# Attention divided with tokens in the free dimension: sums placed by DMA, inverted once a block, multiplied on GpSimd; products behind every fourth unit

## The chip, the cores and the metric

One NeuronCore of a Trainium2 chip runs the whole program. TensorE (PE in the profile) does matrix products into PSUM, VectorE (DVE) and ScalarE (ACT) read PSUM and SBUF, GpSimd (POOL) works on SBUF, and SyncE (SP) issues most DMAs. Each engine runs its own instructions strictly in their order and waits on semaphores. The metric is the device time of one execution in microseconds; lower is better.

## What is computed

A transformer block on x of shape (2, 1024, 128), with modulation from a small condition c, attention of 16 heads of 8 channels, and 16 experts of which each token uses 4:

```
mod = (silu(c) @ wmod).reshape(2, 6, 1, -1)            # sa, ca, ga, sb, cb, gb
h = layernorm(x) * (1 + ca) + sa
q, k, v = h @ Wq.T + bq, h @ Wk.T + bk, h @ Wv.T + bv  # split in 16 heads of 8
q, k = apply_rope(q), apply_rope(k)
attn = softmax(q k^T / sqrt(8)); o = attn v
x = x + ga * (o @ Wo.T + bo)
h = layernorm(x) * (1 + cb) + sb
probs = softmax(h @ router_w + router_b); combine = top 4, renormalised
x = x + gb * sum_e combine_e * (gelu(h @ w1_e + b1_e) @ w2_e + b2_e)
```

## The kernel before

The 2048 tokens are four blocks (NBLK) of 512 queries (TB). The attention stage has sixteen steps (NSTEP): step n takes block n // 4 and a group of four heads (HG = 4, NG = 4). A step has 32 units (UNITS); a unit is one score matmul of 128 keys by 512 queries (`score`, L1294) and one exponential of it on ScalarE (L810, `act_step`). Scores go to three banks in turn (`bank_e`).

The softmax's shift is computed a step ahead. `max_tile` (L1284, TensorE) makes 128 queries by 1024 keys in one of two double banks (`bank_m`), and `maxima` (L1013, VectorE) reduces it to the negated maxima. There are 16 such tiles a step. `tiles_by` spreads them over the units; the first ten belong to step n + 1, the last six to step n + 2 (SKEW = 6). In between, `turn_shift` (L1019, L1021, L1024) cuts the maxima in two bf16 parts and transposes them, and SyncE's `bring_shift` sends them through DRAM into two rows of `Qs`. TensorE waits for them before the first score of the next step.

The values side is `products` (L1307): for each of eight groups of keys, four matmuls (one per head, 32 rows of `bank_o` each) add V times the exponentials. V is staged in `Vs`, whose ninth column of a head is one, so that row 8 of a head's 32 rows holds the softmax's sum. `PV_AT` and `PV_BEFORE` say behind which unit each group stands, one table for each of three phases (n % 3); the last two groups of a step stand in the next step. Then, in the next step, ScalarE copies `bank_o` to `oT` (L817, after unit OUT_AFTER = 6), TensorE transposes it back into `bank_o` with tokens on partitions (`turn_sums`, L1314, at SUMS_AT), and VectorE takes the reciprocal of the 16 sums a partition (L1031) and multiplies (L1033, `divide`), into `attn`. The next products into `bank_o` wait for that.

At the end of step 14 (`ending`, CHAIN_IN) TensorE transposes blocks 0 to 2 of `attn` (`turn_attention`, L1320), VectorE copies them to `attnT` (L1146), and TensorE multiplies with Wo (`out_product`, L1328); VectorE adds the residual (`add_rows`), takes statistics and normalises. The last step (`last_pe_step`, in pairs of scores, LAST_ORDER) carries the transposes of the normalised rows, the products and the router (L1341) of blocks 0 to 2. Block 3 is finished inside the first expert passes. The expert stage has 64 passes of two 128-wide chunks.

GpSimd stages V (`stage_v`, L678) and cuts the expert weights in two parts (`cut_weights`) step by step. SyncE stages queries and keys two steps ahead, brings the shift, and stores and loads weights.

## Time and profile before

| what | value |
|---|---|
| median of three runs | 612.78 us (609.28 to 617.03) |
| the profiled execution | 614.09 us, its span 612.0 us |
| mean granted TensorE clock | 0.942 of full speed |
| TensorE busy | 553.2 us (90%) |
| VectorE busy | 539.4 us (88%) |
| ScalarE busy | 462.6 us (76%) |
| GpSimd busy | 97.1 us (16%) |

The span runs from the first instruction to the last; the device's own time has some 2 us around it. The projections take the first 60 us, the attention stage runs from there to about 405 us and the experts to the end. Busy spans of matmuls are modelled and overlap a little. The rows that matter here are those of one engine in order of time, with the idle time before each in brackets and what ended it.

### The profile page before, as it was taken

The numbers are of one execution on the slowest core, as the hardware profiler recorded it, in microseconds if no ns is written. First come the engines' busy times: TensorE is split into PE (matmuls) and PEld (weight loads), VectorE is DVE, ScalarE is ACT, GpSimd is POOL, SyncE is SP. The second block draws the span as 40 slices with busy tenths as digits, with TensorE's granted clock in tenths as the row PEclk, the third lists the DMA queues.
The fourth block names the chain that finished last, engine by engine and source line by source line (L and its number), as shares of the span: only waits on it lengthen the run. The fifth ranks groups of instructions, "written<-read, shape, count | busy, mean of one in ns | idle before, by whom it ended". The sixth has DMA issues, their size and how long they took to land.

```text
span 612.0 us, 9869 instructions
## 1 busy us (share of the span) xinstructions
PE 553.2 (90%) x3099; PEld 254.7 (42%) x3099; DVE 539.4 (88%) x820; ACT 462.6 (76%) x815; POOL 97.1 (16%) x135
## 2 busy tenths in 40 slices
PE   4775899799999999999999999988899999999996
PEld 3342122122222222122222223435676788888884
DVE  7699889979999999899999995669794999999996
ACT  1531578578888888788888884677875899999995
POOL 2661220210222062102210231100000000000000
PEclk9877599799999998899999988899998999999999
DMA  6389041232343124213431343013244544545322
GB/s 196 81 195 303 19 105 54 54 91 46 76 104 99 51 63 107 81 38 92 106 92 47 72 150 130 0 29 122 70 68 142 186 143 128 165 135 162 99 87 69
DMA packets 52952, 62.11 MB, mean 101 GB/s; under 512 B 7276, under 2 KB 34684, under 8 KB 52904
## 3 DMA queue, kind: packets, MB, share of 16 engines
q1 hardware_dynamic: 50456, 58.37, 35.1%
q10 hardware_dynamic: 2448, 3.15, 1.4%
q8 instruction: 24, 0.39, 0.3%
q14 instruction: 24, 0.20, 0.1%
HBM read 45.46 MB, written 15.99 MB: 100 GB/s over the span
## 4 chain that ended last, share of the span: by engine, by line
PE 45%; DVE 38%; ACT 9%; issue 3%; DMA 2%; POOL 1%; SPq 1%; ACTq 0%; DVEq 0%; POOLq 0%
DVE neg_max L1013 18%; PE bank_o L1307 17%; DVE g_sb L1193 11%; PE bank_e L1294 9%; PE bank_m L1284 6%; ACT g_hi L883 5%; DVE g_lo L1201 5%; PE bank_m L1253 2%; ACT prob L810 2%; DMA cb<-comb_rows 1%; PE bank_m L1452 1%; PE bank_e L1465 1%; PE bank_e L1462 1%; PE bank_m L1453 1%; PE bank_m L1454 1%
## 5 line engine op out<-in xcount | busy, mean ns | idle before, releaser
L1013 DVE TENSOR_REDUCE neg_max<-bank_m 128x1 f32<-128x1024 f32 x256 | 295.7, 1213 | 20.4 <-PE bank_m L1284 19.4
L810 ACT ACTIVATE prob<-bank_e 128x512 f32<-128x512 f32 x480 | 251.0, 605 | 76.7 <-PE bank_e L1294 76.0
L1284 PE MATMUL bank_m<-Ks,Qs 48*128 48x512 bf16 x512 | 141.9, 414 | 24.7 <-DVE neg_max L1013 22.2
L1294 PE MATMUL bank_e<-Qs,Ks 50*128 50x512 bf16 x480 | 146.5, 402 | 5.3 <-ACT prob L810 4.4
L1307 PE MATMUL bank_o<-prob,Vs 128*32 128x512 f32 x1024 | 142.2, 629 | 1.8 <-ACT prob L810 1.3
L1294 PEld LDWEIGHTS bank_e<-Qs,Ks 50*128 50x128 bf16 x480 | 36.9, 95 | 155.3 <-ACT prob L810 133.6
L1193 DVE TENSOR_TENSOR g_sb<-g_sb,cb 128x512 f32<-128x512 f32 x128 | 83.2, 691 | 13.8 <-ACT g_sb L874 7.1
L883 ACT CAST g_hi<-g_sb 128x512 fp32r<-128x512 f32 x128 | 78.4, 623 | 19.4 <-DVE g_sb L1193 13.7
L874 ACT ACTIVATE g_sb<-bank_m,bias 128x512 f32<-128x512 f32 x128 | 85.8, 688 | 5.9 <-PE bank_m L1454 5.9
L1201 DVE TENSOR_TENSOR g_lo<-g_sb,g_hi 128x512 fp32r<-128x512 f32 x128 | 83.1, 690 | 5.8 <-ACT g_hi L883 0.7
L482 POOL TENSOR_TENSOR high_w<-raw_w,ones_w 128x256 fp32r<-128x256 f32 x32 | 20.0, 626 | 257.5 <-DMA raw_w<-in_w 257.5
L1452 PE MATMUL bank_m<-h_hi,w_hi 128*128 128x512 f32 x128 | 51.2, 400 | 0.9 <-DVE h_lo L1083 0.9
L1284 PEld LDWEIGHTS bank_m<-Ks,Qs 48*128 48x128 bf16 x512 | 28.3, 95 | 53.5 <-DVE neg_max L1013 43.0
L1453 PE MATMUL bank_m<-h_lo,w_hi 128*128 128x512 f32 x128 | 50.4, 394 | 0.0
L1454 PE MATMUL bank_m<-h_hi,w_lo 128*128 128x512 f32 x128 | 50.4, 394 | 0.0
L1462 PE MATMUL bank_e<-g_hi,w_hi 128*128 128x512 f32 x96 | 38.6, 402 | 4.6 <-ACT g_hi L883 4.6
L1307 PEld LDWEIGHTS bank_o<-prob,Vs 128*32 128x32 f32 x1024 | 20.7, 110 | 51.5 <-issue 34.7
L1465 PE MATMUL bank_e<-g_lo,w_hi 128*128 128x512 f32 x96 | 38.6, 402 | 0.0
L1463 PE MATMUL bank_e<-g_hi,w_lo 128*128 128x512 f32 x96 | 38.1, 397 | 0.0
L491 POOL TENSOR_TENSOR bias<-b_sb,ones_w 128x2 f32<-128x2 f32 x16 | 7.5, 474 | 132.4 <-ACT g_sb L874 132.4
L1452 PEld LDWEIGHTS bank_m<-h_hi,w_hi 128*128 128x128 f32 x128 | 24.5, 191 | 8.5 <-issue 3.5
L1453 PEld LDWEIGHTS bank_m<-h_lo,w_hi 128*128 128x128 f32 x128 | 24.5, 191 | 4.9
(161 smaller groups left out, 460.9 us busy)
## 6 DMA issues: line engine op xcount, KB each, us to landing
cb<-comb_rows SPq DMA_DIRECT2D x64, 256.0 KB, 3.3
Qs<-q_rows SPq DMA_DIRECT2D x32, 192.0 KB, 4.1
Ks<-k_rows SPq DMA_DIRECT2D x31, 192.0 KB, 4.5
raw_w<-in_w SPq DMA_DIRECT2D x32, 128.0 KB, 2.4
high_rows<-high_w SPq DMA_DIRECT2D x16, 256.0 KB, 2.1
low_rows<-low_w SPq DMA_DIRECT2D x16, 256.0 KB, 2.5
w_hi<-high_rows SPq DMA_DIRECT2D x16, 256.0 KB, 2.7
w_lo<-low_rows SPq DMA_DIRECT2D x16, 256.0 KB, 3.0
```

The lines of the kernel that those rows point to most:

```text
L810: act.activation(prob[:, at:at + wide, :], bank_e[:, bank * TB:(bank + wide) * TB].rearrange("p (a t) -> p a t", t=TB), ACT.Exp, scale=flo ...
L874: act.activation(g_sb[:, q, c, :], bank_m[q][:, c * TB:(c + 1) * TB], ACT.Gelu, bias=bias[p][:, c:c + 1]).then_inc(gelu_ok, 1)
L883: act.copy(g_hi[:, q, c, :], g_sb[:, q, c, :]).then_inc(ghi_ok, 1)
L1013: dve.tensor_reduce(neg_max[q][:, r:r + 1], bank_m[r % 2][:, :], AX.X, ALU.max, negate=True).then_inc(max_ok, 1)
L1193: dve.tensor_tensor(g_sb[:, q, c, :], g_sb[:, q, c, :], cb[k % NCB][:, :], ALU.mult).then_inc(gc_ok, 1)
L1201: dve.tensor_tensor(g_lo[:, q, c, :], g_sb[:, q, c, :], g_hi[:, q, c, :].bitcast(F32), ALU.subtract).then_inc(glo_ok, 1)
L1284: mm = pe.matmul(bank_m[r % 2][:, half * TB:(half + 1) * TB], Qs[q][rows, hh, t * P:(t + 1) * P], Ks[q][rows, hh, :], start=True, stop=True)
L1294: pe.matmul(bank_e[:, bank * TB:(bank + 1) * TB], Ks[p][rows, hh, at * P:(at + 1) * P], Qs[p][rows, hh, :], start=True, stop=True).then_in ...
L1307: mm = pe.matmul(bank_o[hh * VW:(hh + 1) * VW, :], Vs[p][:, half * (KT // 2) + at, hh, :], prob[:, (phase * UNITS + u) % RING, :], start=( ...
L1452: pe.matmul(bank, w_hi[p][:, 0, chunk], h2_hi[:, cols], start=True, stop=False)
L1453: pe.matmul(bank, w_hi[p][:, 0, chunk], h2_lo[:, cols], start=False, stop=False)
L1454: pe.matmul(bank, w_lo[p][:, 0, chunk], h2_hi[:, cols], start=False, stop=True).then_inc(h_mm, 1)
```

## The change

The division is done with tokens in the free dimension, so nothing is transposed back in a step. `Vs` now has ones in eight columns a head, so that the sums stand in eight rows, like the outputs. ScalarE copies `bank_o` to `oT` as before (after unit 10), and SyncE then issues eight DMAs (`bring_sums`): per head, eight rows of outputs to their place in `attnT` and eight rows of sums to the same place in `den`. Once a block VectorE takes the reciprocal of `den` (128x512, `invert_sums`), and GpSimd multiplies (`divide_block`). The reciprocals of blocks 0 to 2 stand in steps 5, 9 and 13, one place ahead of the last of the sixteen maxima; that of block 3 covers 96 partitions, between the second and third `modulate_h2`. The last group of heads of block 3 is divided as before. The products stand behind every fourth unit, by one table for all phases, and three groups of a step stand in the next. GpSimd stages V for step m + 2 at step m. The loops of SyncE and GpSimd are written out.

```diff
-PV_AT = ({13: 0, 16: 1, 19: 2, 22: 3, 28: 4, 31: 5}, {14: 0, 17: 1, 20: 2, 23: 3, 26: 4, 29: 5},
-         {15: 0, 18: 1, 21: 2, 24: 3, 27: 4, 30: 5})
-PV_BEFORE = ({1: 6, 4: 7}, {2: 6, 5: 7}, {0: 6, 3: 7})
-SUMS_AT = (10, 8, 9)
-OUT_AFTER = 6
+PV_AT = {13: 0, 17: 1, 21: 2, 25: 3, 29: 4}
+PV_BEFORE = {1: 5, 4: 6, 8: 7}
+OUT_AFTER = 10
...
-CHAIN_IN = {22: (("turn", 0), ("turn", 1)), 23: (("turn", 2),), 25: (("out", 0),), 26: (("out", 1),), 28: (("out", 2),)}
+CHAIN_IN = {24: 0, 27: 1, 28: 2}
...
+        def bring_sums(sp, n):
+            block, low = n // NG, n % NG * HG * D
+            sp.wait_ge(oT_ok, n + 1)
+            for hh in range(HG):
+                place = slice(low + hh * D, low + (hh + 1) * D)
+                sp.dma_start(attnT[place, block, :], oT[hh * VW:hh * VW + D, :]).then_inc(sums_in, 16)
+                sp.dma_start(den[place, block, :], oT[hh * VW + D:hh * VW + 2 * D, :]).then_inc(sums_in, 16)
...
+            for n in range(1, NSTEP - 2):
+                stage(sp, n + 2, (n + 2) % NBUF)
+                bring_sums(sp, n - 1)
+                bring_shift(sp, n + 1, (n + 1) % NBUF)
+                store_cut(sp, n)
+                load_raw(sp, n + 1)
...
-                pool.memset(Vs[p][:, :, :, D:D + 1], 1.0).then_inc(vones_ok, 1)
+                pool.memset(Vs[p][:, :, :, D:2 * D], 1.0).then_inc(vones_ok, 1)
...
+            def divide_block(n, rows):
+                pool.wait_ge(inverse_ok, n + 1)
+                pool.tensor_tensor(attnT[0:rows, n, :], attnT[0:rows, n, :], den[0:rows, n, :], ALU.mult).then_inc(divided, 1)
...
+                later = m + NBUF - 1
+                if later < NSTEP:
+                    stage_v(later // (2 * NG), later, later % NBUF)
+                cut_weights(pool, m)
+                if m > NG and m % NG == 2:
+                    divide_block(m // NG - 1, P)
...
                         act.wait_ge(pv_mm, n * KT)
+                        wait(act, sums_in, SUMS * (n - 1))
                         act.copy(oT[:, :], bank_o[:, :]).then_inc(oT_ok, 1)
...
+            def invert_sums(n, rows):
+                dve.wait_ge(sums_in, SUMS * min((n + 1) * NG, NSTEP - 1))
+                dve.reciprocal(den[0:rows, n, :], den[0:rows, n, :]).then_inc(inverse_ok, 1)
...
-                    if r == SKEW + 4 and not first:
-                        divide(n - 1, attn_at(n - 1))
+                    if r == MAXU - 2 and n > NG and n % NG == 1:
+                        invert_sums(n // NG - 1, P)
...
-            for n in GROUPS[0]:
-                out_projection(n)
...
-            divide(NSTEP - 2, attn_at(NSTEP - 2))
+            invert_sums(NBLK - 1, (NG - 1) * HG * D)
...
-                    wait(pe, attn_ok, n)
+                    wait(pe, oT_ok, n)
...
-                    if u == SUMS_AT[p] and not first:
-                        turn_sums(n - 1)
```

On VectorE, a step before reads so (step 5; the row of eleven maxima holds six of the tiles that are two steps ahead):

```order
L1013 TENSOR_REDUCE neg_max<-bank_m 128x1 x11
L1031 RECIPROCAL rden<-bank_o 128x16
L1033 TENSOR_TENSOR attn<-bank_o,rden 128x4x32
L1013 TENSOR_REDUCE neg_max<-bank_m 128x1 x5
L1019 CAST shift_parts<-neg_max 128x16
```

The same step in the changed program:

```order
L1029 TENSOR_REDUCE neg_max<-bank_m 128x1 x15
L1045 RECIPROCAL den<-den 128x512
L1029 TENSOR_REDUCE neg_max<-bank_m 128x1
L1035 CAST shift_parts<-neg_max 128x16
```

The small reciprocal and the multiplication are gone from every step, and a wide reciprocal stands in three of them. On TensorE, the stretch dense in products of one step (scores to `bank_e`, tiles to `bank_m`, products to `bank_o`) was:

```order
L1307 MATMUL bank_o<-prob,Vs 32x512 x4
L1294 MATMUL bank_e<-Qs,Ks 128x512
L1284 MATMUL bank_m<-Ks,Qs 128x512 x2
L1294 MATMUL bank_e<-Qs,Ks 128x512 x2
L1284 MATMUL bank_m<-Ks,Qs 128x512 x2
L1307 MATMUL bank_o<-prob,Vs 32x512 x4
L1294 MATMUL bank_e<-Qs,Ks 128x512
L1284 MATMUL bank_m<-Ks,Qs 128x512 x2
L1294 MATMUL bank_e<-Qs,Ks 128x512 x2
L1307 MATMUL bank_o<-prob,Vs 32x512 x4
```

and is now:

```order
L1316 MATMUL bank_o<-prob,Vs 32x512 x4
L1303 MATMUL bank_e<-Qs,Ks 128x512 x2
L1293 MATMUL bank_m<-Ks,Qs 128x512 x2
L1303 MATMUL bank_e<-Qs,Ks 128x512 x2
L1293 MATMUL bank_m<-Ks,Qs 128x512 x2
L1316 MATMUL bank_o<-prob,Vs 32x512 x4
```

Four scores and two tiles lie between two groups, where three scores with one or two tiles lay. On VectorE behind the last maxima, the hand-over was (`h2f` is the modulated row that the router and the experts read):

```order
L1152 TENSOR_SCALAR h2f<-bank_m,mod 128x512 x2
L1031 RECIPROCAL rden<-bank_o 128x16
L1033 TENSOR_TENSOR attn<-bank_o,rden 128x4x32
L1152 TENSOR_SCALAR h2f<-bank_e,mod 128x512
L1094 TENSOR_TENSOR logit<-bank_m,rb_sb 128x64 x2
```

and is now:

```order
L1163 TENSOR_SCALAR h2f<-bank_m,mod 128x512 x2
L1045 RECIPROCAL den<-den 96x512
L1163 TENSOR_SCALAR h2f<-bank_e,mod 128x512
L1109 TENSOR_TENSOR logit<-bank_m,rb_sb 128x64 x2
```

The wide reciprocal took the place of the division of step 14's group of heads.

## Rows read from the trace of the kernel before

**Rows 1.** Costliest group: line, engine, names, shapes, count, busy us, mean ns, idle before.

```profile
L1013 DVE TENSOR_REDUCE neg_max<-bank_m 128x1 f32<-128x1024 f32 x256 | 295.7, 1213 | 20.4 <-PE bank_m L1284 19.4
```

**Rows 2.** Timeline of VectorE: start us, duration us, instruction, count, idle before.

```profile
147.60 0.17 DVE L1019 CAST shift_parts<-neg_max 128x16 bf16<-128x16 f32 x1
...
208.03 0.17 DVE L1019 CAST shift_parts<-neg_max 128x16 bf16<-128x16 f32 x1
...
208.59 8.03 DVE L1013 TENSOR_REDUCE neg_max<-bank_m 128x1 f32<-128x1024 f32 x7
...
221.46 0.24 DVE L1031 RECIPROCAL rden<-bank_o 128x16 f32<-128x16 f32 x1
...
221.95 5.74 DVE L1013 TENSOR_REDUCE neg_max<-bank_m 128x1 f32<-128x1024 f32 x5
...
270.62 0.17 DVE L1019 CAST shift_parts<-neg_max 128x16 bf16<-128x16 f32 x1
```

**Rows 3.** Windows: stretch, length, busy us per engine, granted clock, DMA share, GB/s.

```profile
147.60:208.03 60.43, 56.67 (x400) 13.95 (x396) 57.97 (x63) 51.25 (x100) 9.97 (x15) 1.00 0.33 80
208.03:270.60 62.57, 59.17 (x400) 14.10 (x396) 58.06 (x63) 51.24 (x100) 16.33 (x21) 0.95 0.32 78
100.36:127.35 26.99, 22.91 (x135) 5.29 (x131) 23.57 (x30) 17.62 (x34) 3.71 (x5) 0.81 0.24 61
...
244.00:248.00 4.00, 4.00 (x21) 0.51 (x17) 2.67 (x3) 1.86 (x4) 0.00 (x0) 0.51 0.02 4
...
364.00:368.00 4.00, 4.00 (x20) 0.73 (x16) 3.96 (x6) 3.16 (x7) 3.24 (x8) 0.50 0.75 233
```

**Rows 4.** Line L1013 from 147.6 to 208.03: whom VectorE waited for, us, times.

```profile
  PE bank_m L1284: 1.8, 5
```

**Rows 5.** Timeline of TensorE, product groups and one transposing of the sums.

```profile
202.25 1.06 PE L1307 MATMUL bank_o<-prob,Vs 128*32 128x512 f32 x8
...
204.00 1.07 PE L1307 MATMUL bank_o<-prob,Vs 128*32 128x512 f32 x8
...
205.97 1.07 PE L1307 MATMUL bank_o<-prob,Vs 128*32 128x512 f32 x8
...
219.03 0.66 PE L1314 MATMUL bank_o<-id_f,oT 128*128 128x128 f32 x4
```

**Rows 6.** Groups of VectorE by line and form: reciprocals, and a plain copy.

```profile
L1031 DVE RECIPROCAL rden<-bank_o 128x16 f32<-128x16 f32 x16 | 4.0, 247 | 2.3 <-PE bank_o L1314 2.2
L1146 DVE COPY attnT<-bank_m 128x512 f32<-128x512 f32 x3 | 2.0, 688 | 0.3 <-PE bank_m L1320 0.2
...
L1126 DVE RECIPROCAL crec<-csum 128x12 f32<-128x12 f32 x1 | 0.2, 227 | 0.0
...
L1126 DVE RECIPROCAL crec<-csum 128x4 f32<-128x4 f32 x1 | 0.2, 178 | 0.0
...
L946 DVE RECIPROCAL silu_r<-silu_d 128x2 f32<-128x2 f32 x1 | 0.2, 165 | 0.0
```

**Rows 7.** Timeline of TensorE behind the gates of step 1.

```profile
113.16 0.39 PE L1284 MATMUL bank_m<-Ks,Qs 48*128 48x512 bf16 x2 [2.98 <-DVE neg_max L1013]
```

**Rows 8.** Timeline of SyncE's queue: start us, time of the issue, line, transfer.

```profile
208.69 0.54 SPq L430 DMA_DIRECT2D shift_rows<-shift_T  x1
210.64 0.56 SPq L434 DMA_DIRECT2D Qs<-shift_rows  x2
...
214.97 0.33 SPq L409 DMA_DIRECT2D Ks<-k_rows  x1
```

**Rows 9.** Timeline of the last step: its first scores, oT's copy, third h2f, third router.

```profile
383.64 0.60 PE L1390 MATMUL bank_m<-Qs,Ks 50*128 50x512 bf16 x2
...
388.82 0.59 ACT L832 COPY oT<-bank_o 128x512 f32<-128x512 f32 x1
...
392.26 0.81 DVE L1152 TENSOR_SCALAR h2f<-bank_e,mod 128x512 f32<-128x512 f32 x1 [1.53 <-PE bank_e L1335]
...
397.24 1.07 PE L1341 MATMUL bank_e<-rw_sb,h2f 128*128 128x16 f32 x8
```

More of the change, by code:

```diff
@@ L54 @@
 LOOPS = (NSTEP - 4) // NBUF
[L58 to L62 removed]
+PV_AT = {13: 0, 17: 1, 21: 2, 25: 3, 29: 4}
+PV_BEFORE = {1: 5, 4: 6, 8: 7}
+OUT_AFTER = 10
 WS = 4
[L67 to L70 removed]
+CHAIN_IN = {24: 0, 27: 1, 28: 2}
+LAST_ORDER = {0: (("before", 5),), 1: (("before", 6),), 2: (("before", 7),), 3: (("turn", 0),), 4: (("turn", 1),),
+              5: (("route", 0),), 6: (("products", 0), ("turn", 2)), 7: (("route", 1),), 8: (("products", 1),), 9: (("route", 2),),
+              10: (("products", 2),), 11: (("products", 3),), 13: (("products", 4),), 14: (("products", 5),)}
 SUMS_PAIR = 3
@@ L356, in block_program @@
         N_STORES = 3 * (1 + 2)
-        def by_steps(eng, first, count, body):
-            lone = range(first, first + 2) if first == 0 else range(first + count - 2, first + count)
-            rest = [m for m in range(first, first + count) if m not in lone]
-            if first == 0:
-                for m in lone:
-                    body(m, m % NBUF)
-            with eng.Fori(0, len(rest) // NBUF) as i:
-                for k in range(NBUF):
-                    body(i * NBUF + (rest[0] + k), (rest[0] + k) % NBUF)
-            if first != 0:
-                for m in lone:
-                    body(m, m % NBUF)
+        SUMS = 2 * HG * 16
         def group_of(u):
@@ L574, in _ @@
             load_raw(sp, 1)
-            with sp.Fori(0, LOOPS) as i:
-                for k in range(1, 1 + NBUF):
-                    stage(sp, i * NBUF + (k + 2), (k + 2) % NBUF)
-                    bring_shift(sp, i * NBUF + (k + 1), (k + 1) % NBUF)
-                    store_cut(sp, i * NBUF + k)
-                    load_raw(sp, i * NBUF + (k + 1))
-            stage(sp, NSTEP - 1, (NSTEP - 1) % NBUF)
-            bring_shift(sp, NSTEP - 2, (NSTEP - 2) % NBUF)
-            store_cut(sp, NSTEP - 3)
-            load_raw(sp, NSTEP - 2)
+            for n in range(1, NSTEP - 2):
[4 more added lines that the diff above has]
+                load_raw(sp, n + 1)
             store_cut(sp, NSTEP - 2)
@@ L836, in out_projection @@
             def out_projection(n):
-                act.wait_ge(a_tr, n + 1)
-                act.copy(attnT[:, n, :], bank_w[n]).then_inc(aT_ok, 1)
+                low = (NG - 1) * HG * D
+                act.wait_ge(a_tr, 1)
+                act.copy(attnT[low:, n, :], bank_w[n][low:, :]).then_inc(aT_ok, 1)
             def modulate_h2(n):
@@ L1135, in _ @@
                 maxima(1, 1, r)
-            dve_step(0, 0, first=True)
+            dve_step(0, 0)
             dve_step(1, 1)
@@ L1183, in _ @@
                 low_half(n)
-            divide(NSTEP - 1, attn_at(NSTEP - 1))
+            divide()
             def weigh_units(s, k, turn):
@@ L1367, in pe_step @@
                         max_tile(*tiles[j])
-                    if u in PV_BEFORE[p] and not first:
-                        products(n - 1, (n - 1) % NBUF, (n - 1) % NBUF, PV_BEFORE[p][u])
-                    if u in PV_AT[p]:
-                        products(n, p, p, PV_AT[p][u])
-                    if u == SUMS_AT[p] and not first:
-                        turn_sums(n - 1)
-                    for what, block in CHAIN_IN.get(u, ()) if ending else ():
-                        if what == "turn":
-                            pe.wait_ge(max_ok, NSTEP * MAXU)
-                            turn_attention(block)
-                        else:
-                            out_product(block)
+                    if u in PV_BEFORE and not first:
+                        products(n - 1, (n - 1) % NBUF, (n - 1) % NBUF, PV_BEFORE[u])
+                    if u in PV_AT:
+                        products(n, p, p, PV_AT[u])
+                    if ending and u in CHAIN_IN:
+                        pe.wait_ge(max_ok, NSTEP * MAXU)
+                        out_product(CHAIN_IN[u])
             def pair_of_scores(n, p, j):
@@ L1403, in last_pe_step @@
                             products(n, p, p, which)
-                        elif what == "sums":
-                            turn_sums(n - 1)
                         elif what == "route":
```

65 lines of the change are left out of this document (34 added, 31 removed).

## The prediction

> **What bounds the kernel now.** I read the page's 40 slices first. From about slice 5 to slice 24 TensorE and VectorE both stand at 9 tenths and ScalarE at 8: that is the attention stage, sixteen steps, and the change lies in it and in the hand-over behind it. The costliest group comes next, 256 maxima over PSUM on VectorE, 295.7 us [rows 1]. VectorE's own rows of time then give the rhythm. A step can be timed by the cast of L1019, which stands once in each: 147.60, then 208.03 three steps later, so 60.43 us for three, **20.14 us a step** [rows 2]. In these three steps VectorE is busy for 57.97 us and TensorE for 56.67 [rows 3]. VectorE is thus 96% full, and 0.61 us of its 0.82 us of idleness in a step is waiting for a tile of L1284 (1.8 us in five waits) [rows 3, 4]. ScalarE has 51.25 us in the same stretch [rows 3] and is not the bound. So what counts in a step is VectorE's work first, and second how late TensorE brings the next tile.
>
> Why TensorE brings it late can be seen in its own rows. One product group (four matmuls of L1307) lasts 1.07 us in its row and holds TensorE for about 1.0, and the groups start at 202.25, 204.00 and 205.97, 1.75 to 1.97 us apart, where they lie behind every third unit [rows 5]. In three units VectorE has one and a half tiles to read, 1.5 times 1.135 us (seven in a row take 8.03 us, the first 1.22) [rows 2], so 1.70 us. Where products are dense TensorE is therefore the slower of the two, and in the nine to twelve units without products VectorE and ScalarE lead.
>
> **What the change removes.** (a) VectorE's division. In a row of tiles the next starts 1.135 us after the last; around a division 221.46 to 221.95 lies in between, **0.49 us** [rows 2]. Fourteen divisions (behind steps 1 to 14 of the sixteen) stand among the maxima: 14 times 0.49 is 6.9 us, all on the fullest engine. (b) The four transposes of L1314 on TensorE, 0.66 us a step [rows 5].
>
> **What it spreads.** Products now stand behind every fourth unit nearly throughout (units 1, 4, 8, 13, 17, 21, 25, 29). Four units hold one product group (1.0 us), four scores and two tiles. Three scores with one tile took 0.75 us (1.75 less the group's 1.0), with two tiles 0.97 [rows 5], so about 1.1 to 1.15 us for eight matmuls, 2.15 us in all, against 2.27 us for two tiles on VectorE. TensorE falls just below VectorE everywhere. Following one pattern of twelve units with two buffers, a tile comes late by 0.1 us at most, where it is late five times in three steps now, by 0.37 us on average [rows 4]. I do not trust the hand count fully: of the 0.61 us of waits a step I take 0.4 away. Thirteen steps run in this regime (1 to 13): 5.2 us. The bounds are 0 (nothing gained) and 7.9 (all of it).
>
> **What it adds.** (c) `invert_sums`: a RECIPROCAL of 128x512 on VectorE in steps 5, 9 and 13, one place ahead of the last maximum, and one of 96x512 later. No such shape is in the trace. The nearest by shape is a plain VectorE pass over 128x512, 0.69 us (L1146) [rows 6]. The nearest by operation are four reciprocals: 2 elements a partition take 165 ns, 4 take 178, 12 take 227, 16 (out of PSUM) 247 [rows 6]. That is (227 - 165) / 10 = 6.2 ns for each further element; a cast of 16 takes 170 ns and the pass over 512 688 ns, (688 - 170) / 496 = 1.04 ns for each [rows 2, 6]. A reciprocal is thus some six times as slow per element, and 512 elements cost 227 + 500 x 6.2 = **3.3 us**. Bounds: 0.7 (by shape) and 3.3 (by operation). I take 3.3, since the slope comes out alike from 2 to 4 and from 4 to 12. VectorE is the bound, so each is paid in full: 3 x 3.3 = 9.9 us. Behind it wait the last maximum, the turn of the shift and so the next step's scores; TensorE can fill its two tile banks (about 1.1 us) and then stands, and ScalarE with it.
>
> The trace has one pause of that kind, the gates in step 1: VectorE does eight instructions for them between two maxima, TensorE stands 2.98 us [rows 7], and the step takes 127.35 - 100.36 = 26.99 us in place of 20.14 [rows 3]. Part of that is the clock, see the rivals.
>
> The Trainium skill ("VectorE: DVE Perf Modes", the walkthrough of the 8-slice pipeline) says that reciprocal is an iterative divide with a repeat count of 8. Taken as eight cycles at that page's 0.96 GHz it is an estimate of 8.3 ns an element, 4.3 us for 512, and the sum would be 3 us higher; the rows here say 6.2 ns, and by them I go.
>
> (d) Eight DMAs a step on SyncE's queue (a row of sums and a row of products for each of four heads), behind the four staging DMAs and ahead of the shift's. An issue takes 0.33 us, one for the shift 0.54 [rows 8]; I take 0.43, so about 3.4 us. They can start when ScalarE has copied oT, behind ten units of a step, and the shift is turned near unit 22, twelve units of 0.6 us later, less 0.6 for the copy, so 6.5 us: SyncE is free 3 us before, and the shift goes out in time. Cost 0; without that cover a step would lose what the queue is late, at most 3.4 us. (e) The copy into oT moves from unit 6 to unit 10 with a further wait, on DMAs of a step earlier: 0. The products that follow stand at unit 13, whose score already needs eleven exponentials: 0. (f) Three multiplications of 128x512 on GpSimd, at thrice VectorE's pass 2.1 us each, on an engine busy 9.97 of 60.43 us [rows 3]: hidden; the last is wanted at unit 28 of step 14, some 20 us after it can start. Staging V a step earlier in GpSimd's order waits for products that are done by unit 8: 0.
>
> **The hand-over (steps 14 and 15).** Gone are twelve fp32 transposes of L1320, three times what four of L1314 take, so nearly 2 us of TensorE [rows 5], and three copies, 2.0 us, on VectorE ahead of `add_rows` [rows 6]. The transposes stand in TensorE's order between the scores, so I take 1.8 us off; a product group (1.0) moves from step 14 into step 15 and is neither lost nor won there, but step 15 loses its transposes (0.6). Added is the fourth reciprocal between the second and the third `modulate_h2`. It must wait for the sums of step 14: oT is copied at 388.82 now (to 389.4), eight issues take 3.4 us, and landing takes about 1.95 us (issue 208.69 to the dependent issue 210.64) [rows 8, 9], so it starts some 5.4 us behind the copy and ends 3.3 us later. The third `h2f`, now at 392.26 after waiting 1.53 us for TensorE, would come about 15 us into step 15, where TensorE wants its router at about 12 to 14 us (397.24 - 383.64 = 13.6 now) [rows 9]. In order as it is, TensorE loses some 1.5 to 3.5 us; I take 2.5. Together -1.8 - 0.6 + 2.5 = +0.1 us. Bounds -2.4 and +4.
>
> **The sum**, against the profiled execution's own 614.09: -6.9 - 5.2 + 9.9 + 0.1 = -2.1, so 612.0. That execution is 0.2% above the median of the three runs shown (612.78); in terms of the median it is 610.7. I say 611.0. The expert stage behind it is untouched.
>
> **The rivals.**
> 1. Half clock, which ends slower. TensorE's granted clock falls from 2.4 to 1.2 GHz at times; now twice without any pause (0.51 of full from 244 to 248, 0.50 from 364 to 368), and once around the gates' pause (mean 0.81 of that step) [rows 3]. Three steps with such a stretch take 270.62 - 208.03 = 62.59 us in place of 60.43: 2.2 us each [rows 2, 3]. What comes before is a stretch in which TensorE does little. If each of the three reciprocals brings one and the other two stay, 611.0 + 3 x 2.2 = **617.6**. For it: the gates' row [rows 7]. Against: TensorE stood 0.8 us longer there, in the stretch poor in products, where a reciprocal meets a dense one. It decides once two of three bring one. The Trainium skill ("TensorE: Matmul & The Clock Gate", the part on oscillation) says that gaps in TensorE's work between bursts bring the throttled clock back; the trace agrees once, behind the gap of 2.98 us.
> 2. The opposite: the two stretches without a pause go, since the long run of units without products goes, and the waits vanish wholly. 611.0 - 4.4 - 2.7 = **604**.
> 3. A long reciprocal is as cheap as a copy: 0.7 in place of 3.3, three times, and the hand-over gets 2 us back: 611.0 - 7.8 - 2 = **601**. Against it stand four rows on one line.
> 4. SyncE's queue is late: the eight DMAs hold the shift up by, say, 1 us a step, 14 us: **625**. For it: eight more issues now lie between a step's staging and its shift; against: 3 us of slack by the count above.
> 5. The change does not do what it says (TensorE, not VectorE, keeps the step at 20.1 us): -6.9 and -5.2 fall to about -4, **619**.
>
> **How the numbers follow.** The forecast 0.52, rival 1 0.15, rival 2 0.14, rival 3 0.07, rival 4 0.05, rival 5 0.07. The predicted time is the first. The range takes in rivals 1, 2 and half of 3 and of 5: 602 to 619; the first case alone spans 606 to 615. A difference of 2% is 12.3 us, about what a measurement of this kernel can tell from no change: faster by more than that (under 600.5) is rival 3 at its best or 2 and 3 in part, 0.08; slower (over 625) is half of rival 4 and a little of 5, 0.05; within 0.87.
>
> **What the next profile would show.** The RECIPROCAL of 128x512 at 3.3 us with three of them among the maxima; the cast's distance at 19.2 us in plain steps and 22.5 in steps 5, 9 and 13; waits of L1013's successor for tiles at 0.2 us a step; shift DMAs issued within 0.3 us of the turn; a third `h2f` that waits for VectorE itself and a router that waits for it. The prediction is wrong if the reciprocal is short, if plain steps stay at 20 us, or if granted clock falls behind each reciprocal.

## The result and the profile after

| | before | changed |
|---|---|---|
| median, 4 runs each | 611.03 us (608.32 to 617.03) | **632.19 us** (631.99 to 634.95) |
| ratio | 1 | **1.037** (95% interval 1.0328 to 1.0412) |
| span of the profiled execution | 612.0 us | 630.5 us |
| mean granted TensorE clock | 0.942 | 0.940 |

The kernel became 21 us slower; the forecast of 611.0 us and its range to 619 missed. The span grew by 18.5 us. From the first cast of L1019 (now L1035) to the last lie 332.2 us, 314.5 before, so 17.7 of the 18.5 us. Behind the last cast, in the hand-over and the experts, the changed kernel takes 1.2 us more, and ahead of the first 0.4 less.

The costliest groups of the changed kernel's page, the first of which answers to [rows 1]:

```profile
L1029 DVE TENSOR_REDUCE neg_max<-bank_m 128x1 f32<-128x1024 f32 x256 | 299.2, 1215 | 32.9 <-PE bank_m L1293 31.2
L821 ACT ACTIVATE prob<-bank_e 128x512 f32<-128x512 f32 x480 | 250.4, 605 | 93.7 <-PE bank_e L1303 93.7
L1303 PE MATMUL bank_e<-Qs,Ks 50*128 50x512 bf16 x480 | 146.7, 404 | 19.3 <-ACT prob L821 18.2
```

VectorE was meant to wait less for tiles. It waits 31.2 us where it waited 19.4, and TensorE stands 18.2 us ahead of scores, waiting for ScalarE's exponentials. The kernel before had 4.4 us in that row:

```profile
L1294 PE MATMUL bank_e<-Qs,Ks 50*128 50x512 bf16 x480 | 146.5, 402 | 5.3 <-ACT prob L810 4.4
```

The windows of whole steps, from cast to cast, and of three stretches inside them (columns as in [rows 3]):

```profile
188.96:212.34 23.38, 20.67 (x127) 4.38 (x127) 19.34 (x19) 15.94 (x32) 4.54 (x6) 0.85 0.33 75
212.34:232.56 20.22, 18.65 (x132) 4.30 (x128) 19.17 (x19) 17.01 (x35) 3.32 (x5) 1.00 0.39 86
232.56:253.35 20.79, 18.85 (x132) 4.21 (x128) 19.16 (x19) 17.02 (x35) 3.33 (x5) 1.00 0.38 85
253.35:277.61 24.26, 20.14 (x138) 4.27 (x130) 22.42 (x21) 18.68 (x37) 3.32 (x5) 1.00 0.32 73
277.61:301.22 23.61, 21.40 (x122) 4.48 (x126) 19.35 (x19) 15.45 (x31) 4.54 (x6) 0.78 0.32 74
...
322.01:343.41 21.40, 19.26 (x136) 4.17 (x128) 19.31 (x20) 17.01 (x35) 3.32 (x5) 1.00 0.37 83
366.49:390.66 24.17, 21.80 (x124) 4.34 (x124) 19.36 (x20) 15.57 (x31) 7.09 (x13) 0.79 0.49 159
101.01:123.47 22.46, 19.02 (x132) 4.15 (x128) 20.87 (x28) 17.02 (x35) 3.33 (x5) 1.00 0.35 79
189.00:197.00 8.00, 7.19 (x35) 1.43 (x36) 6.24 (x8) 3.64 (x7) 0.00 (x0) 0.57 0.33 101
278.00:289.00 11.00, 9.84 (x46) 1.65 (x42) 8.02 (x8) 5.22 (x10) 0.00 (x0) 0.53 0.37 105
367.00:378.00 11.00, 9.83 (x44) 1.51 (x43) 7.62 (x8) 5.33 (x10) 3.86 (x5) 0.53 0.30 93
```

Plain steps come in three lengths, one for each phase: 20.22, 20.79 and 21.40 us, 20.80 on average, where three took 60.43 [rows 3] and 19.2 each was predicted. VectorE is busy for 19.17 of 20.22 us and for 19.31 of 21.40, 95 to 90%, no longer 96%. The step with a reciprocal (253.35 to 277.61) takes 24.26 in place of 21.40, and the step behind it 23.61 in place of 20.22, with the clock at half for most of 278 to 289. The same pair stands around 188.96 and 366.49.

VectorE around the second reciprocal (columns as in [rows 2]), and TensorE behind all three:

```profile
273.15 3.34 DVE L1045 RECIPROCAL den<-den 128x512 f32<-128x512 f32 x1
276.41 1.16 DVE L1029 TENSOR_REDUCE neg_max<-bank_m 128x1 f32<-128x1024 f32 x1
277.61 0.17 DVE L1035 CAST shift_parts<-neg_max 128x16 bf16<-128x16 f32 x1
```

```profile
188.98 0.39 PE L1293 MATMUL bank_m<-Ks,Qs 48*128 48x512 bf16 x2 [2.02 <-DVE neg_max L1029]
...
277.63 0.39 PE L1293 MATMUL bank_m<-Ks,Qs 48*128 48x512 bf16 x2 [2.01 <-DVE neg_max L1029]
...
366.52 0.39 PE L1293 MATMUL bank_m<-Ks,Qs 48*128 48x512 bf16 x2 [1.80 <-DVE neg_max L1029]
```

The reciprocal takes 3.34 us; TensorE fills its two tile banks, then stands for 1.8 to 2.0 us, and its clock falls behind each of the three.

What makes the plain step long is seen where products are dense. TensorE between two product groups, and ScalarE in the same stretch:

```profile
229.66 1.07 PE L1316 MATMUL bank_o<-prob,Vs 128*32 128x512 f32 x8
230.66 0.39 PE L1303 MATMUL bank_e<-Qs,Ks 50*128 50x512 bf16 x1
230.66 0.60 PE L1293 MATMUL bank_m<-Ks,Qs 48*128 48x512 bf16 x2
230.89 0.59 PE L1303 MATMUL bank_e<-Qs,Ks 50*128 50x512 bf16 x2
231.73 0.39 PE L1303 MATMUL bank_e<-Qs,Ks 50*128 50x512 bf16 x1 [0.25 <-ACT prob L821]
231.83 0.50 PE L1293 MATMUL bank_m<-Ks,Qs 48*128 48x512 bf16 x2
232.27 1.06 PE L1316 MATMUL bank_o<-prob,Vs 128*32 128x512 f32 x8
```

```profile
228.47 2.06 ACT L821 ACTIVATE prob<-bank_e 128x512 f32<-128x512 f32 x4 [0.41 <-PE bank_e L1303]
231.08 2.06 ACT L821 ACTIVATE prob<-bank_e 128x512 f32<-128x512 f32 x4 [0.54 <-PE bank_e L1303]
233.69 2.06 ACT L821 ACTIVATE prob<-bank_e 128x512 f32<-128x512 f32 x4 [0.54 <-PE bank_e L1303]
```

Scores have three banks. While a product group runs, ScalarE empties all three and then waits. Behind the group TensorE issues three scores at once; the fourth has no bank until ScalarE has done the first of them. Only then come that score and the next group. So the four exponentials (2.06 us) and the wait for the first score behind the group (0.54 us) stand one after the other: 2.60 us, and the groups are 2.61 us apart (229.66, 232.27). Where three units lie between groups [rows 5] the fourth score is behind the next group, and the distance is 1.75 to 1.97. Of the distances of four units in this step most are 2.61 us and some 2.39; at 2.61 for every four units 32 units would take 20.9 us, and the plain steps take 20.2 to 21.4. That the number of banks is the reason is read from these rows: no run has another number of banks.

The hand-over on VectorE and TensorE, answering to [rows 9]:

```profile
411.12 3.35 DVE L1045 RECIPROCAL den<-den 96x512 f32<-96x512 f32 x1 [6.01 <-DMA den<-oT]
414.39 0.71 DVE L1163 TENSOR_SCALAR h2f<-bank_e,mod 128x512 f32<-128x512 f32 x1
```

```profile
415.15 1.89 PE L1352 MATMUL bank_e<-rw_sb,h2f 128*128 128x16 f32 x8 [4.72 <-DVE h2f L1163]
```

**The span's 18.5 us, summed.** The fifteen distances from cast to cast, each set against the plain step of its own phase (19.69, 20.49 and 20.25 us before; 20.22, 20.79 and 21.40 now):

| term | us |
|---|---|
| plain pace, 62.41 for 60.43 in three steps, five times | +9.9 |
| three reciprocals in their own steps (3.08, 2.86, 2.86 over the phase) | +8.8 |
| half clock behind them (1.98, 3.39, 3.38) | +8.8 |
| the gates' step: 6.50 above its phase before, 1.67 now | -4.8 |
| the two stretches at half clock of before [rows 3] gone (2.16, 2.14) | -4.3 |
| the first of the fifteen: 1.59 above its phase before, 0.93 now | -0.7 |
| behind the last cast (+1.2) and ahead of the first (-0.4) | +0.8 |

That is the 18.5 measured. The terms are differences of times; which cause stands behind each is what the experiments were for.

The gates' term has its likely cause outside the new division, though no run tests it alone. Before, GpSimd was cutting weights while VectorE did its eight instructions for the gates, and these took 4.07 us (107.82 to 111.89); TensorE stood 2.98 us [rows 7] and its clock fell. In the changed kernel nothing ran on GpSimd then, the same eight took 1.86 us (108.74 to 110.60), TensorE stood 1.50 us and the clock stayed. One of the eight before, with GpSimd's instruction beside it:

```profile
109.92 0.57 DVE L969 TENSOR_SCALAR gsgn<-mod 128x2 f32<-128x2 f32 x1
109.68 0.79 POOL L482 TENSOR_TENSOR high_w<-raw_w,ones_w 128x256 fp32r<-128x256 f32 x1
```

and the same one now:

```profile
110.06 0.16 DVE L985 TENSOR_SCALAR gsgn<-mod 128x2 f32<-128x2 f32 x1
```

### The profile page after: what moved, and what is told of

Same layout as the page of the kernel before. It is cut to its first block, busy times and chain, and to the rows that moved or that the text cites. A ratio compares the mean times of both kernels' runs of the same rounds, so it can differ in the third digit from the quotient of the medians.

```text
span 630.5 us, 9501 instructions
## 1 busy us (share of the span) xinstructions
PE 553.4 (88%) x3027; PEld 246.2 (39%) x3027; DVE 545.5 (87%) x791; ACT 460.8 (73%) x815; POOL 102.5 (16%) x140
## 4 chain that ended last, share of the span: by engine, by line
PE 49%; DVE 31%; ACT 12%; issue 4%; DMA 2%; SPq 1%; POOL 1%; ACTq 0%; DVEq 0%; POOLq 0%
PE bank_o L1316 19%; PE bank_e L1303 13%; DVE g_sb L1202 10%; DVE neg_max L1029 10%; PE bank_m L1293 7%; ACT g_hi L898 5%; DVE g_lo L1210 5%; ACT prob L821 4%; PE bank_m L1262 2%; DVE den L1045 2%; DMA cb<-comb_rows 1%; PE bank_m L1457 1%; PE bank_m L1459 1%; PE bank_m L1458 1%; PE bank_e L1470 1%
## 5 line engine op out<-in xcount | busy, mean ns | idle before, releaser
L1029 DVE TENSOR_REDUCE neg_max<-bank_m 128x1 f32<-128x1024 f32 x256 | 299.2, 1215 | 32.9 <-PE bank_m L1293 31.2
L1303 PE MATMUL bank_e<-Qs,Ks 50*128 50x512 bf16 x480 | 146.7, 404 | 19.3 <-ACT prob L821 18.2
L1293 PE MATMUL bank_m<-Ks,Qs 48*128 48x512 bf16 x512 | 130.7, 416 | 27.8 <-DVE neg_max L1029 25.3
L1316 PE MATMUL bank_o<-prob,Vs 128*32 128x512 f32 x1024 | 145.0, 641 | 0.0
L1303 PEld LDWEIGHTS bank_e<-Qs,Ks 50*128 50x128 bf16 x480 | 35.2, 95 | 186.9 <-ACT prob L821 161.0
L898 ACT CAST g_hi<-g_sb 128x512 fp32r<-128x512 f32 x128 | 78.5, 622 | 20.1 <-DVE g_sb L1202 14.6
L680 POOL TENSOR_TENSOR Vs<-v_all,bv_sb 128x256 f32<-128x256 f32 x16 | 11.5, 725 | 238.1 <-PE bank_o L1316 238.0
L1459 PEld LDWEIGHTS bank_m<-h_hi,w_lo 128*128 128x128 f32 x128 | 24.3, 190 | 5.2
```

Of the source, the lines that this page charges most:

```text
L898: act.copy(g_hi[:, q, c, :], g_sb[:, q, c, :]).then_inc(ghi_ok, 1)
L1029: dve.tensor_reduce(neg_max[q][:, r:r + 1], bank_m[r % 2][:, :], AX.X, ALU.max, negate=True).then_inc(max_ok, 1)
L1293: mm = pe.matmul(bank_m[r % 2][:, half * TB:(half + 1) * TB], Qs[q][rows, hh, t * P:(t + 1) * P], Ks[q][rows, hh, :], start=True, stop=True)
L1303: pe.matmul(bank_e[:, bank * TB:(bank + 1) * TB], Ks[p][rows, hh, at * P:(at + 1) * P], Qs[p][rows, hh, :], start=True, stop=True).then_in ...
L1316: mm = pe.matmul(bank_o[hh * VW:(hh + 1) * VW, :], Vs[p][:, half * (KT // 2) + at, hh, :], prob[:, (phase * UNITS + u) % RING, :], start=( ...
L1459: pe.matmul(bank, w_lo[p][:, 0, chunk], h2_hi[:, cols], start=False, stop=True).then_inc(h_mm, 1)
```

## Experiments

Three theories of the plain step were tried first: the loop over the three score banks sets it; VectorE's own work does; or the new way of dividing does, with its DMAs. The letters in the expectations are each run's own. For the rest the question was what a reciprocal costs with all that follows it, and when the clock falls.

**VectorE's work cut.** The changed kernel, each maximum over half of the keys, and the exponent scaled down so that nothing overflows; the output is another.

```diff
-dve.tensor_reduce(neg_max[q][:, r:r + 1], bank_m[r % 2][:, :], AX.X, ALU.max,
+dve.tensor_reduce(neg_max[q][:, r:r + 1], bank_m[r % 2][:, 0:TB], AX.X, ALU.max,
```

> The changed kernel with each maximum taken over half its keys (512 in place of 1024 columns, so VectorE's pass takes about 0.7 in place of 1.2 us), and the exponent scaled by 0.1; shift and softmax are then not the reference's. Theory A (the step is paced by the loop from a product group over ScalarE's exponential back to the fourth score): groups stay 2.6 us apart and a plain step stays above 19.5 us, though VectorE has some 8 us less to do. Theory C (VectorE's tiles still pace the step): a plain step falls to 17 us or less.

The time was 615.71 us. The group of maxima:

```profile
L1029 DVE TENSOR_REDUCE neg_max<-bank_m 128x1 f32<-128x512 f32 x256 | 169.7, 686 | 141.7 <-PE bank_m L1293 141.2
```

Some 8 us of VectorE's work per step were taken away, and VectorE now waits 141.2 us for tiles; yet plain steps take 20.11, 20.55 and 20.87 us. Three take 61.5 us in place of 62.4, 4.4 us over the stage. The rest of the 16.5 us won lies elsewhere: 6.0 us ahead of the first cast (52.46 in place of 58.45), 2.3 in the steps with a reciprocal and 6.6 in those behind them, while 3.2 are lost behind the last cast. The theory that VectorE's work sets the plain step falls: half a microsecond of division taken off VectorE could bring next to nothing here. This is one execution, but its plain steps agree with each other within 0.01 us.

**The old places.** The changed kernel with the places of before for products and copy; what is left of the change is the way of the sums.

```diff
-PV_AT = {13: 0, 17: 1, 21: 2, 25: 3, 29: 4}
-PV_BEFORE = {1: 5, 4: 6, 8: 7}
-OUT_AFTER = 10
+PV_AT = ({13: 0, 16: 1, 19: 2, 22: 3, 28: 4, 31: 5}, {14: 0, 17: 1, 20: 2, 23: 3, 26: 4, 29: 5},
+         {15: 0, 18: 1, 21: 2, 24: 3, 27: 4, 30: 5})
+PV_BEFORE = ({1: 6, 4: 7}, {2: 6, 5: 7}, {0: 6, 3: 7})
+OUT_AFTER = 6
```

> The changed kernel with the products at their old places (behind every third unit, two groups in the next step, oT copied after unit 6, the old order in the last step): only the way of dividing is new. Theory A: the plain steps grew because four units do not fit three score banks. Behind a group TensorE issues three scores at once, the fourth waits until ScalarE has read the first (1.0 for the group, 0.4 for a score to arrive, 0.6 for the exponential, 0.5 for the fourth score and its tile: 2.6 us), and the next group stands behind it. Then groups stand 1.75 to 1.97 us apart again, three plain steps take 58 to 59.5 us in place of 62.4, and the whole about 620 us; the three wide reciprocals still cost what they cost. Theory B: it is the new division (eight more DMAs a step, longer issues, writes into SBUF) that slows the steps: three plain steps stay at 62 and the time at 630 or more.

632.86 us (632.18 to 638.51; ratio 1.0398, 1.0332 to 1.0465). The groups are 1.75 to 1.97 us apart again (194.30, 196.05), and an undisturbed phase takes 19.43 us in place of 20.22, so the places of the products set the pace, and the new way of dividing does not. But the gain went elsewhere. Windows of 1 us inside a step without any reciprocal:

```profile
200.00:201.00 1.00, 0.88 (x4) 0.21 (x4) 1.00 (x2) 1.00 (x4) 1.00 (x2) 1.00 0.10 21
201.00:202.00 1.00, 0.94 (x7) 0.23 (x9) 1.00 (x2) 1.00 (x4) 0.93 (x1) 0.58 0.19 35
202.00:203.00 1.00, 1.00 (x9) 0.16 (x8) 1.00 (x2) 0.48 (x1) 0.00 (x0) 0.50 0.11 23
```

The clock falls there at the end of the units without products; the longest pause of TensorE's in the 10 us ahead of it is 0.52 us. Counted in windows of 1 us from 80 to 460 us, the clock is at half in twelve stretches, about 75 us in all; the changed kernel has 34 us, the kernel before 32. The old places have lost the transposes of L1314 that stood in the middle of those units.

**The transposes kept.** The kernel above, with TensorE's four transposes of `oT` a step at their old places. Nothing reads them.

```diff
+SUMS_AT = (10, 8, 9)
...
+            def turn_only(n):
+                pe.wait_ge(oT_ok, n + 1)
+                for t in range(BT):
+                    pe.transpose(bank_o[:, t * P:(t + 1) * P], oT[:, t * P:(t + 1) * P], id_f[:, :])
...
+                    if u == SUMS_AT[p] and not first:
+                        turn_only(n - 1)
```

> The run with old places, and TensorE once more does its four transposes of oT a step in the stretch without products (their result is read by nobody): the same schedule with 15 x 0.6 us more work. Theory A (the clock falls since this stretch became emptier when the transposes went): the half clocks of plain steps go from thirteen stretches and 75 us to what the kernel before had and the reciprocals bring, and the time falls by 5 to 12 us against the run with old places, to 621 to 628. Theory B (half clock there has another cause, such as the writes of the DMAs or the missing division): the time stays at 632 or grows by up to 5 us.

621.76 us (616.76 to 622.46; ratio 1.0155, 1.0101 to 1.0209): **11 us less than without these transposes**, for 0.66 us more work a step. Five stretches at half clock are left up to 460 us, 31 us, and a plain step stays whole:

```profile
203.90:223.32 19.42, 18.29 (x132) 4.38 (x125) 18.89 (x19) 16.98 (x34) 3.32 (x5) 1.00 0.40 90
```

**Reciprocals replaced by copies.** In the changed kernel and, apart, in the one with the old places, each wide reciprocal became a plain copy of the same shape, so the division is left out.

```diff
-                dve.reciprocal(den[0:rows, n, :], den[0:rows, n, :]).then_inc(inverse_ok, 1)
+                dve.tensor_copy(den[0:rows, n, :], den[0:rows, n, :]).then_inc(inverse_ok, 1)
```

> The changed kernel with its four wide reciprocals replaced by plain copies of the same shape (the division is left out, so the output is not the reference's). Theory A: each reciprocal costs its 3.3 us less about 0.3 of slack, and behind it TensorE's clock is at half for 6 to 9 us, another 2.0 to 3.4 us a time; a copy takes 0.7 us and brings no half clock. Three times (2.9 - 0.4 + 2.9) is 16 us, the hand-over gives 2 more: about 614 us. Theory B: the half clock comes anyway, as it did twice before without a pause: 3 x 2.5 + 2 are saved, 622 us.

614.64 us (ten runs, 611.8 to 615.58; ratio 1.0064, 1.0041 to 1.0087), 17.6 us less. A copy takes 0.42 us:

```profile
271.25 0.42 DVE L1045 COPY den<-den 128x512 f32<-128x512 f32 x1
```

Between 80 and 460 us the clock is at half only in 188 to 195, about 400 to 403 and 444 to 448. Four reciprocals last 13.4 us, the copies 2.8 (the first took 1.51), so 10.6 of the 17.6 us are the instructions themselves, and most of the rest is the clock behind them. Plain steps stay at 20.22, 20.79 and 21.40.

The stretch from 188 to 195 stands behind the first copy, and it costs 3.3 us (24.70 for 21.40). GpSimd was adding to `x_sb` just then (181.93 to 186.78), the copy took 1.51 us and the cast behind it 1.08 where it takes 0.17, and TensorE stood 1.84 us. So the wide reciprocal is not the only thing that brings such a pause in this step.

> The changed kernel with the old places of the products and with each of the four wide reciprocals replaced by a plain copy of the same shape, so the division is left out. It asks whether the half clock at the old places (75 us of it outside the start) is brought by the reciprocals or by the missing transposes. By the theory that the transposes' absence lets the clock fall by itself, about 50 to 60 us of half clock stay and the time is 618 to 622 (632.9 less 11 to 14 for the reciprocals' own 12 us). If the reciprocals bring it all, half clock falls to some 15 us and the time to 603 to 608.

619.65 us (612.97 to 624.03; ratio 1.011, 1.0042 to 1.0177), as the theory of the missing transposes has it. Its profiled execution was the longest of the four (624.03 us) and shows eleven stretches at half clock, 75 us in all, with no reciprocal. For example:

```profile
178.00:186.00 8.00, 8.00 (x36) 1.49 (x33) 6.52 (x7) 5.57 (x12) 7.04 (x7) 0.57 0.09 16
```

The other three executions took 612.97 to 621.38 us at a mean granted clock of 0.915 to 0.93, where the kernel before has 0.938 to 0.954 in the same runs: they too spend longer at half clock, the shortest of them least. So at the old places the missing transposes bring the half clock, and the reciprocals some 13 us on top. How often the clock falls differs from one execution to the next.

**Reciprocals in four pieces.** At the old places, each wide reciprocal cut in four of 128 columns between maxima, and the last one moved ahead of the last division.

```diff
-                    if r == MAXU - 2 and n > NG and n % NG == 1:
-                        invert_sums(n // NG - 1, P)
+                    if r in (7, 9, 11, 13) and n > NG and n % NG == 1:
+                        invert_piece(n // NG - 1, P, (r - 7) // 2)
```

> The products at their old places, and each wide reciprocal cut in four pieces of 128 columns, which stand behind the maxima 7, 9, 11 and 13 of steps 5, 9 and 13; that of the last block (96 partitions) stands ahead of the last division, where VectorE waits for 2.2 us. Theory A: a piece takes about 0.95 us, a pause that the two tile banks nearly cover, so TensorE never stands for 2 us and the half clocks behind the reciprocals go; VectorE's 3.6 us a block are still paid in part. Against the run with old places alone 3 x 2.9 + 3 us less: about 609 us. Theory B (half clock does not hang on the length of the pause): within 3 us of the run with old places.

618.47 us (615.62 to 619.71; ratio 1.012, 1.0065 to 1.0174), 14 us less than in one piece, but 9 over what I expected, for the half clock of the old places stayed (about 58 us in twelve stretches). A piece takes 0.94 us:

```profile
263.30 0.94 DVE L1048 RECIPROCAL den<-den 128x128 f32<-128x128 f32 x1
```

**Products three or six units apart.** This keeps distances that are multiples of the three banks, and spreads the products all the same.

```diff
+PV_AT = ({13: 0, 16: 1, 19: 2, 25: 3, 28: 4, 31: 5}, {14: 0, 17: 1, 20: 2, 26: 3, 29: 4},
+         {15: 0, 18: 1, 21: 2, 24: 3, 30: 4})
+PV_BEFORE = ({1: 5, 4: 6, 7: 7}, {5: 6, 8: 7}, {0: 5, 6: 6, 9: 7})
```

> The changed kernel with products 3 or 6 units apart in place of 4 (behind units 13, 16, 19, 25, 28, 31, 37, 40 in the first phase, and so on), so that a group always stands behind the same score bank. Theory A: a distance of 3 costs 1.86 us, any longer one about 0.65 + 0.49 us a unit (2.6 for 4, 3.6 for 6). With some 16 distances of 3 in three steps in place of none, three plain steps take some 3 to 4 us less than 62.4, so 58.5 to 59.5; the reciprocals and their half clocks stay. Stretches without products are 6 units long at most, so the clock falls behind the reciprocals and seldom elsewhere. Total 632 - 12 x 1.1, so 617 to 620 us. Theory B (the mean distance of four units decides, whatever its shape): 630 to 634.

625.37 us (621.88 to 626.63; ratio 1.0225, 1.0177 to 1.0273), 6.8 less than behind every fourth, a miss by five or more. Undisturbed steps take 20.1 to 20.2 us, 60.4 for three, so 2.0 of the 62.4 are won back, not three or four; with the transposes kept, the old places make 59.8. The expectation had 1.86 us for a distance of three units and 3.6 for one of six. Three units took 1.75 to 2.04 us, but six took 3.59 to 4.17 (206.84 to 211.01 the longest), up to 0.70 us a unit, which is no better than behind every fourth.

The first reciprocal's pause here is longer than any in the changed kernel, and the clock did not fall behind it:

```profile
188.70 0.39 PE L1294 MATMUL bank_m<-Ks,Qs 48*128 48x512 bf16 x2 [2.17 <-DVE neg_max L1030]
```

```profile
189.00:197.00 8.00, 6.95 (x52) 1.42 (x48) 7.97 (x9) 6.17 (x12) 0.00 (x0) 1.00 0.49 142
```

**The sums inverted compactly.** The eight rows a head hold the same sum. Here one DMA a step takes a row per head to DRAM, and once a block they come back as 128x64, are inverted, and are spread again by a DMA that reads each row eight times. SyncE issues five DMAs for the sums in a step in place of eight, and the last reciprocal stands ahead of the top-4 choice. The places are those of three or six.

```diff
-                dve.reciprocal(den[0:rows, n, :], den[0:rows, n, :]).then_inc(inverse_ok, 1)
+                dve.reciprocal(den_c[0:rows, n, :], den_c[0:rows, n, :]).then_inc(inverse_ok, 1)
...
+            sp.dma_start(den_c[0:heads * D, b, :], sum_rows[b, 0:heads, :].rearrange("h (j t) -> (h j) t", j=D))
...
+            sp.dma_start(den[0:heads * D, b, :], inv_rows[b, 0:heads, :].unsqueeze(1).broadcast_to([heads, D, TB]))
```

> The products 3 or 6 units apart, and the sums inverted in compact form: one row of sums a head goes to DRAM (five DMAs a step in place of eight), comes back as 128 x 64, is inverted, goes back and comes in with eight copies of each row. The reciprocal has 64 elements a partition in place of 512: 0.55 us by 6.2 ns an element. Theory A: no pause, no half clock behind it; against the run with distances of 3 and 6 alone 3 x (2.9 - 0.4 + 2.9) and 3 us of the hand-over less, so 600 to 604 us, faster than the kernel before. If the longer way over DRAM or the queue is late, a plain step grows by the wait and the gain falls.

608.5 us (ten runs, 605.7 to 611.03; ratio 0.9969, 0.9937 to 1.0002): 16.9 us less than with the wide reciprocals, and level with the kernel before. The reciprocal:

```profile
268.60 0.54 DVE L1071 RECIPROCAL den_c<-den_c 128x64 f32<-128x64 f32 x1
```

One step is 5 us longer than its phase here all the same (25.25 for 20.2), and no reciprocal does it. VectorE, GpSimd and TensorE around its start:

```profile
184.52 2.29 DVE L1063 TENSOR_TENSOR shift_parts<-neg_max,shift_parts 128x16 bf16<-128x16 f32 x1
182.09 4.68 POOL L732 TENSOR_TENSOR x_sb<-x_sb,bo_g 128x1024 f32<-128x1024 f32 x2
188.22 0.39 PE L1319 MATMUL bank_m<-Ks,Qs 48*128 48x512 bf16 x2 [1.88 <-DVE neg_max L1055]
```

The subtraction that cuts the shift takes 0.17 us elsewhere. Here it ends when GpSimd's addition ends, TensorE stands 1.88 us, and the clock is at half from 190 to 197.

**Both together.** The compact inverse at the old places with the transposes kept; and, apart, transposes added at unit 12 to the kernel just above.

> The old places of the products with TensorE's four transposes of oT kept in each step (nothing reads them), and the reciprocal made compactly (the sums gathered through DRAM as 128x64, inverted in one 0.54 us instruction, spread back by DMA), the fourth ahead of the top-4 choice of block 0. If the wide reciprocals cost here what they cost behind the places of three and six (625.4 to 608.5, 17 us), the time is 621.8 - 17 = 605. If the kept transposes had already saved part of the half clock that the reciprocals brought, it is 607 to 610. Plain steps at 59.8 us for three, the three steps with a reciprocal not longer than these.

**603.65 us** (six runs, 599.5 to 607.42; ratio 0.9894, 0.9848 to 0.994), against 610.73 for the kernel before in the same runs. This version is faster than the kernel before, by 1.1%. Its profiled execution is the shortest of the six. Its six steps from 242.02 on:

```profile
242.02:302.21 60.19, 56.41 (x400) 13.73 (x396) 57.26 (x58) 51.38 (x100) 11.21 (x16) 1.00 0.40 90
302.21:362.40 60.19, 56.70 (x400) 13.68 (x396) 57.25 (x58) 51.37 (x100) 11.46 (x17) 1.00 0.36 91
```

Each three hold one reciprocal, and no half clock. VectorE has 57.26 us of work there, 57.97 before [rows 3], and the time is 60.19 for 60.43: of 0.71 us taken off VectorE 0.24 arrive. In the attention stage behind its first 20 us only 232 to 240 ran at half clock.

GpSimd's addition to `x_sb` runs from 174.38 to 179.06 here, done before the shift is cut:

```profile
180.10 0.17 DVE L1064 TENSOR_TENSOR shift_parts<-neg_max,shift_parts 128x16 bf16<-128x16 f32 x1
```

The step behind it takes 20.04 us and not 25.25. That is 5 of the 9 us between this profiled execution and that of the compact inverse at three or six, and it is chance of timing: nothing in the edit moved the addition on purpose, and no run moves it alone.

> Products three or six units apart with the compact reciprocal (608.5 us before), and in addition four transposes of oT a step on TensorE behind the copy at unit 12, which nothing reads. If transposes keep the clock up here too, the remaining stretches at half clock in the attention stage (about 23 us of them) go and the time is 604 to 606. If they only help where the stretch is emptiest, the 0.66 us a step is partly paid, 608 to 612.

607.87 us (607.17 to 611.71; ratio 0.9962, 0.9934 to 0.9989), not to be told from 608.5. In one profiled execution each, the stretches at half clock from 80 to 460 us went from five (20 us) to four (17 us). With products three or six units apart the transposes make no difference to the time. The longest stretch left, 190 to 197, is again that behind GpSimd's addition: the subtraction takes 2.29 us and TensorE stands 1.88, which transposes cannot mend.

## Why the prediction was wrong

- **What it spreads** is the step that failed. I added TensorE's own times for four units (one group, eight matmuls, 2.15 us) and set them against VectorE's 2.27 for two tiles; "TensorE falls just below VectorE everywhere" followed. The 2.15 counted no wait between TensorE and ScalarE. The true period is 2.61 us in most places. No row of the trace of before shows four units between groups: they lay three units apart, as many as there are score banks [rows 5]. The term of -5.2 us, and with it (a), the -6.9 us of divisions, became +9.9: 22 us of the miss. The experiment on VectorE's work shows that its load did not matter; that the distance of three gives 1.75 to 1.97 again shows that the places did it. Two of the prediction's own signs of being wrong, plain steps at 20 us and more and a clock that falls behind each reciprocal, both came.
- **What it removes**, (a): correct in its instructions, worth nothing behind every fourth unit, and less than half elsewhere: with the places of before and the transposes kept three steps take 59.8 us for 60.43, where three divisions of 0.49 went. VectorE was 96% busy, but the tiles behind the division came no sooner.
- (b), the four transposes at 0.66 us: gone, and seen as a pure gain. At the old places they were what kept the clock up; leaving them out there costs 11 us. In the change itself products at unit 8 and 13 stand in their stead, and no plain step lost its clock.
- (c), 3.3 us for a reciprocal of 128x512, was right: 3.34, and 2.9 to 3.1 in the step. The slope over small shapes in [rows 6] was enough: 0.54, 0.94 and 3.34 us for 64, 128 and 512 elements are 6.25 ns each. The Trainium skill ("VectorE: DVE Perf Modes", the walkthrough of the 8-slice pipeline) states a repeat count of 8 for it, from which my estimate was 4.3 us; the measurement decides: 6.25 ns would be six cycles at that page's 0.96 GHz and not eight.
- **Rival 1** (half clock behind each reciprocal, 15%) happened, behind all three, at 2.0 to 3.4 us each, not 2.2. Its mechanism was right and its chance too low: I held TensorE's dense work ahead of the pause against it, and the clock fell all the same. The Trainium skill ("TensorE: Matmul & The Clock Gate", the part on oscillation) says that gaps between bursts bring the throttled clock back; in the changed kernel the trace agrees three times of three, behind 2.02, 2.01 and 1.80 us. Not every such gap does it: with products three or six units apart a pause of 2.17 us left the clock whole, and so did one of 2.16 us with the old places and the transposes kept.
- **Rival 2**'s half happened as well: both stretches without a pause went, and so did the gates', which was in no term; 9.1 us together. The gates' share of 4.8 goes with GpSimd's timing rather than with products or division: its work no longer stood beside VectorE's gates. The prediction looked at GpSimd's work only as time on a free engine (f). I had these as alternatives, where they are parts that add up: the half clocks that came (8.8) and those that went nearly cancel.
- **Rival 5** (TensorE keeps the step at 20.1 us) had the right place and the wrong sign. It was bounded by no gain, because I knew of nothing that could make the step longer than before.
- (d), (e), (f): no visible cost. An issue from `oT` takes 0.62 to 0.68 us, not 0.43, so eight take 5.3 and not 3.4; the shift still goes out in time in a plain step, but only 1.8 us of slack are left, where I had counted 3 (the last issue ends at 231.45, the shift's starts at 233.22). GpSimd's multiplication takes 1.26 us, estimated 2.1.
- **The hand-over**: +1.2 behind the last cast for +0.1, within its bounds. The router waited 4.72 us for the fourth reciprocal where 1.5 to 3.5 were expected, for the eight issues are longer; a half clock (414 to 422) came behind it. The missing transposes and copies paid for most of that.

SyncE's rows behind the copy of `oT` and the shift's:

```profile
226.11 0.66 SPq L437 DMA_DIRECT2D attnT<-oT  x1
...
230.83 0.62 SPq L438 DMA_DIRECT2D den<-oT  x1
233.22 0.56 SPq L422 DMA_DIRECT2D shift_rows<-shift_T  x1
```

## What to carry to other kernels

Where two engines hand tiles to each other through a small ring of buffers, sum the loop of both engines from burst to burst, not each engine by itself, before work is spread "evenly". Here, with three buffers, a burst behind every third unit took 0.58 to 0.66 us a unit and one behind every fourth mostly 0.65. A multiple of the ring's size is no rule by itself, for six units took 0.60 to 0.70. A term for work taken off an engine needs a row that shows the next input ready earlier. And work that looks superfluous on TensorE may be holding its clock, so price a removal there in both clock states, and read the granted clock of that stretch afterwards. Last, before a difference of a few microseconds is put down to an edit, compare the length of small instructions on the same step in both traces: here GpSimd's work beside VectorE's moved by some microseconds, and gave 4.8 us in one place and took 5 in another.

## What the runs showed of the hardware unexpectedly

- Four fp32 transposes of 128x128 (0.66 us in a step of 19.4 to 20.3) decided whether TensorE's clock fell in the units without products: 75 us at half clock without them, 31 with them, 11 us of time. TensorE's longest pause in the 10 us ahead of the fall at 201 us, shown above, was 0.52 us; what exactly about the stretch brings the clock down was not settled.
- Behind pauses of TensorE of 1.8 to 2.0 us it fell each time in the changed kernel, for about 6 to 11 us; two pauses of 2.16 and 2.17 us in other runs brought no fall. At half clock a product group of eight lasts 1.93 us and not 1.06.
- While GpSimd worked on SBUF, small instructions of VectorE on SBUF grew: a subtraction of 128x16 from 0.17 to 2.29 us, a copy of 128x512 from 0.42 to 1.51, the eight gate instructions from 1.86 to 4.07. The maxima, which read PSUM, kept their 1.2 us, and the reciprocal of 128x512 took 3.34 us beside GpSimd's addition (184.50, addition from 183.39) as elsewhere.
- A DMA of eight rows from one SBUF tensor to another takes SyncE 0.62 to 0.68 us to issue, where a load from DRAM takes 0.33 to 0.46.
